# Block sums of a pair module: the pair weights are copied into contiguous slots on ScalarE, and the products with ab stream 128 columns instead of 64

### What is the reference?

```python
# z: (1, 256, 64, 128); protein_pair: (1, 256, 256, 64); compound_pair: (1, 64, 64, 64); all float32
z = layernorm(z, ln_w, ln_b)
ab = sigmoid(z @ gate_w + gate_b) * (z @ lin_w + lin_b) * z_mask     # (1, 256, 64, 64): i or k, j, c
g = sigmoid(z @ eg_w + eg_b)
block1 = einsum('bikc,bkjc->bijc', protein_pair, ab)                 # sum over k = 0..255, per channel c
block2 = einsum('bikc,bjkc->bijc', ab, compound_pair)                # sum over k = 0..63, per channel c
out = g * (layernorm(block1 + block2, lnc_w, lnc_b) @ as_w + as_b) * z_mask
# then x + out, a layer norm, and a top-2 mixture of 8 experts over its 16384 rows
```

### Which lines change?

For each pair of channels ScalarE copies the four 128x128 weight blocks out of `PPb` into one of four contiguous slots (`ppc`, in `work`), and TensorE takes its weights from there. Each of the four products with `ab` now streams 128 columns: the channel's 64 columns of `AB` and 64 columns of zeros, from a border of zeros that `AB` has got at either end (`ABz`), so that each product adds to both channels' columns of PSUM. TensorE signals per pair, not per bank; ScalarE's copies of the banks are woven between its copies of weights. Scratch regions in `work` move so that they don't overlap with the slots.

```diff
+PAIRS = C // 2
...
-        AB = sb("AB", [P, IC, C, NC])
+        ABz = sb("ABz", [P, NC + IC * C * NC + NC])
+        AB = ABz[:, NC:NC + IC * C * NC].rearrange("p (h c j) -> p h c j", h=IC, c=C)
...
+        ppc = work[:, 0:2048].rearrange("p (s d k i) -> p s d k i", s=4, d=2, k=IC)
...
-        choices = [Choice(work, NC, 0, 512, 1024, 2816, 3712, 4608, 5376),
+        choices = [Choice(work, NC, 2048, 2560, 2048, 2944, 4224, 3584, 4672),
...
 # ScalarE
-                for m in range(8):
-                    act.wait_ge(s.blk_done, h * 8 + m + 1)
+                act.wait_ge(pp_loaded[h], 16 * 16)
+
+                def blk_copy(m):
+                    act.wait_ge(s.blk_done, PAIRS * h + 4 * m + 4)
                     act.activation(B[:, :, 8 * m:8 * m + 8].rearrange("p j c -> p c j"),
                                    ps[2 + m % 4][:, :].rearrange("p (c j) -> p c j", c=8), ACT.Copy).then_inc(s.blk_copied, 1)
 
+                for q in range(PAIRS):
+                    if q >= 4 or h:
+                        act.wait_ge(s.blk_done, PAIRS * h + q - 3 if q >= 4 else PAIRS * h)
+                    act.activation(ppc[:, q % 4, :, :, :], PPb[:, :, :].rearrange("p i (k c) -> p c k i", c=C)[:, 2 * q:2 * q + 2, :, :],
+                                   ACT.Copy).then_inc(s.pp_copied, 1)
+                    if q >= 6 and q % 4 == 2:
+                        blk_copy(q // 4 - 1)
+                blk_copy(PAIRS // 4 - 1)
...
 # VectorE
+            dve.memset(ABz[:, 0:NC], 0.0)
+            dve.memset(ABz[:, NC + IC * C * NC:], 0.0)
...
 # TensorE
-                pe.wait_ge(pp_loaded[h], 16 * 16)
                 pe.wait_ge(s.cp_done, 2)
-                PPv = PPb[:, :, :].rearrange("p i (k c) -> p k i c", c=C)
+                whole = NC + IC * C * NC + NC
+
+                def beside_zeros(k, c, d):
+
+                    at = NC + (k * C + c) * NC
+                    if d == 0:
+                        return bass.AP(ABz[:, :].tensor, at, [[whole, P], [whole - NC - at, 2], [1, NC]])
+                    return bass.AP(ABz[:, :].tensor, 0, [[whole, P], [at, 2], [1, NC]])
+
...
                         pe.matmul(o, ABT[:, c // 2, :], CPz[:, c:c + 2, :].rearrange("p c j -> p (c j)"), start=True, stop=False)
+                        pe.wait_ge(s.pp_copied, PAIRS * h + c // 2 + 1)
                         for d in range(2):
-                            o = ps[2 + m % 4][:, (a + d) * NC:(a + d + 1) * NC]
-                            pe.matmul(o, PPv[:, 0, :, c + d], AB[:, 0, c + d, :], start=False, stop=False)
-                            i = pe.matmul(o, PPv[:, 1, :, c + d], AB[:, 1, c + d, :], start=False, stop=(d == 1))
-                    i.then_inc(s.blk_done, 1)
+                            for k in range(IC):
+                                i = pe.matmul(o, ppc[:, c // 2 % 4, d, k, :], beside_zeros(k, c + d, d), start=False, stop=(d == 1 and k == IC - 1))
+                        i.then_inc(s.blk_done, 1)
```

More of the change, by code:

```diff
@@ L273, in build @@
             "x_normP x_normA norm_step x_shift x_prod x_stat x_aggr x_var x_rs zT_psum zT_copied proj_done sig_done ab_done "
-            "abT_psum abT_copied blk_done blk_copied "
+            "abT_psum abT_copied pp_copied blk_done blk_copied "
             "stat_done aggr w_var var_done rs_done b_step b_ready b_norm bT_psum bT_copied as_done as_mul x1_done "
@@ L336, in _ @@
                     sp.wait_ge(s.tail_done, 1)
-                sp.wait_ge(s.blk_done, 8 * (h + 1))
+                sp.wait_ge(s.blk_done, PAIRS * (h + 1))
                 def load_gates(n, u):
@@ L481, in _ @@
                         move_rows(g)
-                    pool.wait_ge(s.blk_done, 16)
+                    pool.wait_ge(s.blk_done, 2 * PAIRS)
                     set_keep(1)
@@ L1080, in _ @@
                     if h:
-                        pe.wait_ge(s.blk_done, 8 * h)
+                        pe.wait_ge(s.blk_done, PAIRS * h)
                     if m >= 2 or h:
```

### What does the profiler show before the change?

One profiled execution on the slowest core, in us unless ns is written; L12 is line 12 of the kernel. 1 busy time (PEld: TensorE's weight loads), 2 busy tenths in 40 slices (PEclk: granted clock), 3 DMA queues, 4 the chain that ended last, 5 costly groups with the idle time before them and its releaser, 6 DMA issues.

```text
span 1050.2 us, 24831 instructions
## 1 busy us (share of the span) xinstructions
PE 815.2 (78%) x7186; PEld 721.7 (69%) x7187; DVE 633.5 (60%) x2185; ACT 544.0 (52%) x1183; POOL 584.1 (56%) x547
## 2 busy tenths in 40 slices
PE   3689899476499747642909898998985989989893
PEld 2578899365399726530207887897884989989893
DVE  5765200699720178967128787987873767767672
ACT  1669411356221145531107676786763768767672
POOL 4455000344245188858763675776672767767674
PEclk9999855588855568885558998999997999999897
DMA  9993100577111124472313333343323343434430
GB/s 255 334 293 114 56 1 0 160 206 227 48 33 43 47 85 133 135 223 80 126 51 99 110 123 119 121 131 106 122 92 112 111 133 99 133 104 132 121 89 20
DMA packets 124019, 124.21 MB, mean 118 GB/s; under 512 B 21886, under 2 KB 91415, under 8 KB 123963
## 3 DMA queue, kind: packets, MB, share of 16 engines
q1 hardware_dynamic: 90212, 80.24, 27.1%
q0 software_dynamic: 15296, 34.64, 9.5%
q10 hardware_dynamic: 18456, 8.67, 2.9%
HBM read 77.21 MB, written 48.68 MB: 120 GB/s over the span
## 4 chain that ended last, share of the span: by engine, by line
PE 61%; DVE 13%; POOL 10%; issue 9%; ACT 3%; DMA 2%; SPq 1%; DVEq 1%; ACTq 0%; POOLq 0%
POOL row_dram L472 6%; PE ps L1197 6%; PE ps L1198 6%; PE ps L1199 6%; PE ps L1217 6%; PE ps L1218 6%; PE ps L1220 6%; PE ps L1110 5%; PE ps L1066 5%; PE ps L1109 5%; PE ps L1176 3%; PE ps L1106 3%; DVE stats L873 2%; POOL rs L451 2%; PE ps L1211 1%
## 5 line engine op out<-in xcount | busy, mean ns | idle before, releaser
L1023 DVE TENSOR_TENSOR rows<-AB,rows 128x512 f16<-128x512 f32 x280 | 193.9, 693 | 94.6 <-ACT rows L678 93.1
L510 POOL DMA_INDIRECT row_dram<-PPb x140 | 160.8, 1149 | 89.8 <-DVE PPb L1032 50.0
L513 POOL DMA_INDIRECT out<-PPb x140 | 160.7, 1148 | 84.1 <-DVE PPb L1032 44.8
L677 ACT ACTIVATE AB<-ps 128x512 f32<-128x512 f32 x280 | 168.7, 603 | 54.4 <-PE ps L1199 46.6
L1217 PE MATMUL ps<-PPb,rows 128*128 x1120 | 187.6, 221 | 0.0
L1218 PE MATMUL ps<-PPb,rows 128*128 x1120 | 187.4, 221 | 0.0
L678 ACT ACTIVATE rows<-ps 128x512 f16<-128x512 f32 x280 | 169.6, 606 | 0.0
L1197 PE MATMUL ps<-B,PPb 128*128 128x256 f16 x560 | 157.0, 280 | 4.0 <-issue 4.0
L1198 PE MATMUL ps<-B,PPb 128*128 128x256 f16 x560 | 157.1, 280 | 0.0
L1199 PE MATMUL ps<-B,PPb 128*128 128x256 f16 x560 | 157.0, 280 | 0.0
L1220 PE MATMUL ps<-PPb,rows 128*128 x1120 | 155.3, 221 | 0.0
(11 more groups left out here) (232 smaller groups left out, 1713.9 us busy)
## 6 DMA issues: line engine op xcount, KB each, us to landing
PPb<-row_dram SPq DMA_DIRECT2D x70, 264.0 KB
PPb<-in_L_conv_protein_pair SPq DMA_DIRECT2D x32, 512.0 KB, 6.2
PPb<-row_dram SPq DMA_DIRECT2D x70, 136.0 KB
rows<-in_x SPq DMA_DIRECT2D x32, 256.0 KB, 6.1
g_dram<-work ACTq DMA_DIRECT2D x32, 256.0 KB, 2.4
work<-g_dram SPq DMA_DIRECT2D x32, 256.0 KB, 2.8
ABT<-in_x SPq DMA_DIRECT2D x32, 256.0 KB, 3.0
row_dram<-PPb POOLq DMA_INDIRECT x140
```

The lines of the kernel that those rows point to most:

```text
L510: pool.indirect_dma_start(row2_dram, bass.IndirectOffsetOnAxis(ap=Rw[:, u, b, POS:POS + 1].bitcast(u32), axis=0), Rw[:, u, b, :], None, bo ...
L513: pool.indirect_dma_start(out_rows, bass.IndirectOffsetOnAxis(ap=Rw[:, u, b, TOK:TOK + 1].bitcast(u32), axis=0), Rw[:, u, b, 0:D], None, b ...
L677: act.activation(Hf[:, u % 2, q, :], full, ACT.Gelu, scale=1.0 / SCALE)
L1023: dve.tensor_tensor(rest[:, part], Hf[:, u % 2, q, :], high[:, part], ALU.subtract).then_inc(h_parts[q], 1)
```

### What were the times without the change?

| what | before |
| --- | --- |
| time, median of 3 runs (range) | 1050.1 us (1049.4 to 1050.79) |
| the profiled execution's own time / its span | 1051.97 us / 1050.2 us |
| busy share of PE, PEld, DVE, ACT, POOL | 78%, 69%, 60%, 52%, 56% |
| first product of the block sums, half 0 / half 1 | at 119.22 us / at 293.34 us |
| last bank copied by ScalarE begins, half 0 / half 1 | at 187.79 us / at 362.28 us |
| PE busy and granted clock, 150 to 188 us | 37.75 us of 38, 0.50 |
| PE busy and granted clock, 328 to 362 us | 34.00 us of 34, 0.50 |
| ACT busy, 150 to 188 us | 4.33 us of 38 |
| ScalarE, 128x512 f32 SBUF to SBUF, L624 | 620 ns |
| ScalarE, 128x512 f32 PSUM to SBUF, written contiguously, L588 | 594 ns |
| ScalarE, 128x512 f32 PSUM to SBUF, written with a stride, L593 | 1030 ns |

### What did the forecast say?

TensorE's block sums were taken to bound the stretch: 32 x 1.40 = 45 us a half plus 1 to 3 us, saving about 22 us per half, 43 in all, hence 1007 us, range 998 to 1030.

### What happened to the run time?

The kernel now needs 5.6% less time.

The changed kernel takes 991.82 us (median of 4 runs, 989.45 to 992.93) against 1049.82 us before (1049.4 to 1050.79): the ratio is 0.9443, with a 95% interval of 0.9423 to 0.9464.

The account below looks back on a forecast made before the run.

Parts of the forecast that it names:

- The block sums alone set this stretch, and nothing behind takes the gain back: Block-sum stages: TensorE alone sets their 68.6 us a half; what the stage loses, the span loses, twice.
- 43 in all: Both block-sum stages: about 22 us saved per half, none of it taken back behind.
- Strided loads hold the products, nearly the same at either clock: Block sums before the change: four strided products a pair, about 0.42 us each, held by strided loads at either clock.
- The granted clock decides, and it will be full: Block sums: full clock expected, 1.40 us a pair; at half clock 2.65 us and about 1083 us, slower given 0.10.
- The few us at half clock expected at the start of half 1: Block-sum stage of half 1: some us at half clock at the start, then full clock.
- Five products of 0.28 us, 1.40 us a pair at full clock: TensorE's pairs in the block sums: five contiguous 128-column products at 0.28 us, so 32 x 1.40 = 45 us a half.
- the 1 to 3 us that the forecast had added: Each block-sum stage: 1 to 3 us on top of the pairs' 45 us a half.
- the forecast's 22: Each block-sum stage: about 22 us saved per half.
- ScalarE stays just hidden, 5.2 us per four pairs at most under TensorE's 5.6: ScalarE's copies in the block sums: 3.5 to 5.2 us per four pairs with one bank copy, hidden under TensorE's 5.6.

### Why was the prediction wrong, point by point?

**The main cause.** The block sums (32 pairs of channels in each of two stages, one for each half of the rows) became faster because two things came together: the contiguous weights, and a full clock that the wider stream holds. A pair went from 2.15 us to 1.19. One pair of channels, and what the kernel took:

| weights, columns streamed per product with ab | clock 0.50 | clock 1.00 | kernel |
| --- | --- | --- | --- |
| strided, 64 (before) | 2.15 us | 1.96 us, a few pairs | 1049.82 us |
| strided, 128 with zeros | not seen | 1.97 us | 1040.36 us |
| contiguous, 64 | 2.14 us | 1.12 us | 1018 to 1052 us, by the clock |
| contiguous, 128 with zeros (the change) | not seen | 1.12 us, 1.19 with waits for copies | 991.82 us |

At half clock, contiguous weights gain nothing (2.15 to 2.14); with strided ones a full clock gains 8% (2.15 to 1.97). Together they gain 48% of TensorE's time per pair. The zeros add no time at full clock, 1.12 us a pair with or without them. They keep the clock: with them it was 1.00 through both stages in the profiled run, and the four runs lay within 3.5 us of one another. Without them it fell to 0.50 in both stages of one profiled run and in one of the two stages of another. A filler product that adds nothing to the sums kept the clock full as well (1014.5 us, its own time being added: 1.55 us a pair). Why such work holds the clock stays open, and so does whether it would raise a clock that has fallen: in all these runs the clock stood at 1.00 when the stage began.

**The block sums alone set this stretch, and nothing behind takes the gain back: right.** The two stages lost 30.24 and 30.57 us and the span 59.3 us; the forecast had said 43 in all.

**Strided loads hold the products, nearly the same at either clock: right at full clock, wrong at half.** With the weights strided and the clock full for whole stages, a product still took 0.44 us and a pair 1.97. At half clock a pair took 2.14 us with contiguous weights and 2.15 with strided ones, so there the stride is not what holds the products. The Trainium skill, in "SBUF — State Buffer" (the note on SBUF's cachelines, in the section "Door 1: The DMA port swizzle"), says that accesses which go to a new 16-byte line each pay a penalty. The weights' elements lie 512 bytes apart, and the trace agrees in direction: 0.44 against 0.22 us a product, and 1076 against 626 ns for ScalarE's copy of 512 elements.

**The granted clock decides, and it will be full: right in the outcome, half right in the reason.** The forecast expected 1.00 because the new products have contiguous weights and 128 columns, as transposes that had kept the full clock; and it linked the fall to 0.50 in the kernel before to the strided loads. The 128 columns mattered: with 64, the clock fell in three of the four profiled stages though the weights were contiguous. The stride did not: with strided weights and zeros the clock was 1.00 through both stages. The few us at half clock expected at the start of half 1 did not come: the transposes ahead of it had already brought the clock to 1.00.

**Five products of 0.28 us, 1.40 us a pair at full clock: this is the step that failed.** A pair measured 1.12 us, 0.22 a product. The 0.28 was read from the start of a 128-column product to the start of a 64-column product behind it. That interval is 0.28 where the next product has 64 columns, with strided or with contiguous weights (122.64 to 122.92 with contiguous weights and no zeros), and 0.22 where the next has 128 (121.73 to 121.95 with strided weights and zeros). In a row of unequal products an interval between starts isn't the time of the first one; why the start shifts is not shown. The error is 32 x (1.40 - 1.12) = 9 us a half. It is the whole miss of the stages: a half took 32 x 1.12 = 35.8 us and 2.5 us more, which lies within the 1 to 3 us that the forecast had added, so a half lost 30.4 us and not the forecast's 22. Of the 18 us in both halves, 1.5 went outside the stages, and the rest up to the 15 us between the forecast 43 and the measured 58.0 is within the scatter of the runs.

**ScalarE stays just hidden, 5.2 us per four pairs at most under TensorE's 5.6: wrong, but small.** The bound for ScalarE held (4.74 us per four pairs, a copy about 1.0 us), but TensorE needs only 4.5, so ScalarE became the pace. With copies that read without the stride, a copy took 626 ns, TensorE no longer waited inside the stage and a stage took 36.33 us in place of 38.33. ScalarE's pace thus makes up 2.0 of the 2.5 us that a half takes beyond its products.

### What carries over to other kernels?

Price a product from a run of equal products, start to start, and not from one interval in a mixed sequence. Where a stage runs at half clock, price each part of a change at both clocks before judging it: here a better layout was worth nothing at one (2.15 to 2.14 us a pair) and 43% of the time at the other (1.97 to 1.12), and padding that looked like waste was what made the layout pay. When TensorE halves its time, look next at the engine that feeds it: ScalarE went from 4.33 busy us in 38 to 37.00, and the last 2 us a half are its own.

### What did the runs show of the hardware that was not expected?

In the kernel before, the clock fell while TensorE was busy without a gap, from the first product of the stage at 119.22 us on (stretch, length, PE busy and records, granted clock, DMA share, GB/s):

```profile
119.00:122.00 3.00, 2.78 (x15) 1.00 0.00 0
122.00:125.00 3.00, 3.00 (x17) 0.88 0.00 0
125.00:128.00 3.00, 3.00 (x16) 0.50 0.00 0
```

With contiguous weights and 64-column products it stayed at 0.50 while PE was busy 67.00 of 67 us. There it had fallen at the start of the stage, right behind two short waits for ScalarE (0.69 and 0.47 us in half 0); the changed kernel has the same two waits, and its clock stayed at 1.00. The Trainium skill, in "TensorE: Matmul & The Clock Gate" (Part 1), says that the clock gate goes by how busy the engine has been and lets through 1.2 or 2.4 GHz. The two levels agree with the 0.50 and 1.00 here, but the profile's busy column does not tell the clock: with strided weights and zeros, PE busy 30.00 of 30 us went with a clock of 1.00.

One and the same kernel also got either clock for the same kind of stage, 1.00 in half 0 and 0.50 in half 1 of a single execution without the zeros, and its runs differ by up to 33 us (1018.41 to 1051.78). With the zeros the four runs lay within 3.5 us.
